# Scan stage: ten of sixteen units' drives on TensorE, B's rows transposed by TensorE, the gate one unit earlier

## The diff under test

The 16 places are given to the couples of states in a new order (`AT`). Five couples, that is ten places (1, 3, 5, 6, 8, 9, 11, 12, 14, 15), have their drives made by TensorE, one (13) by GpSimd and five by VectorE. The decays of TensorE's places have two buffers instead of one. The columns of B come as rows in one transfer and are transposed by TensorE into the free columns of `aux_ps`, from where ScalarE copies them. The gate of the pair before stands behind the second unit, not the third. The rows of u, dt and B are asked for two pairs ahead, inside the pair. ScalarE lays 40 diagonals in a pair instead of 32 and copies three rows of B instead of four.

```diff
@@ -794,24 +794,39 @@
     BLOCKS = PAIR // HALF
     PLACES = STATES
     LEAD = 4
-    EARLY = 3
-    ORDER = [m // 2 + (m % 2) * (STATES // 4) for m in range(STATES // 2)]
-    POOL_DRIVES = (6, 14)
-    PE_DRIVES = tuple(range(1, PLACES, 2))
-    DVE_DRIVES = [p for p in range(PLACES) if p not in POOL_DRIVES + PE_DRIVES]
+    EARLY = 2
+    AT = ((0, 2), (1, 3), (4, 7), (5, 6), (8, 9), (10, 13), (11, 12), (14, 15))
+    PE_COUPLES = (1, 3, 4, 6, 7)
+    B_COUPLES = (0, 2, 5)
+    FIRST_PE = 2 * len(B_COUPLES)
+    ON_PE = STATES - FIRST_PE
+    POOL_DRIVES = (13,)
+    PE_DRIVES = tuple(p for o in PE_COUPLES for p in AT[o])
+    OTHERS = [p for p in range(PLACES) if p not in PE_DRIVES]
+    DVE_DRIVES = [p for p in OTHERS if p not in POOL_DRIVES]
     NDVE, NPOOL, NPE = len(DVE_DRIVES), len(POOL_DRIVES), len(PE_DRIVES)
-    COUPLES = NPE // 2
+    COUPLES, NB = len(PE_COUPLES), len(B_COUPLES)
     LAYS = 2 * BLOCKS
-    LAG = 5
-    FIRST_PE = STATES // 2
+    LAID_FROM = 5
+    STEPS = COUPLES * LAYS // 2
+    DRIVEN_AT = {1: 5, 2: 6, 3: 8, 5: 9, 6: 11, 8: 12, 9: 14, 11: 15}
+    KEEP_B = {2: 1, 8: 2}
 
     def couple(p):
...
+    def first_state(o):
+
+        return 2 * B_COUPLES.index(o) if o in B_COUPLES else FIRST_PE + 2 * PE_COUPLES.index(o)
+
+    def lay_place(step):
+
+        return LAID_FROM + step * PLACES // STEPS
...
-        decay_sb = [sc.sb(f"decay_sb{j}", [P, PAIR]) for j in quarters]
-        kept_decay = [tile[:, :].rearrange("p (b t) -> p b t", b=2) for tile in decay_sb]
+        decay_sb = [[sc.sb(f"decay_sb{r}{j}", [P, PAIR]) for j in quarters] for r in range(2)]
+        kept_decay = [[tile[:, :].rearrange("p (b t) -> p b t", b=2) for tile in pair] for pair in decay_sb]
...
-        bT = [sc.sb(f"bT{s}", [P, BLOCKS, STATES - FIRST_PE]) for s in slots]
+        b_rows = [sc.sb(f"b_rows{s}", [STATES, PAIR]) for s in slots]
+        bT = [sc.sb(f"bT{s}", [P, BLOCKS, ON_PE]) for s in slots]
...
@@ -879,9 +896,11 @@
                                  ).then_inc(done, 16)
 
                 def load(t, s):
-                    n = number(t, s)
                     for tile, x in ((inner[s], U), (steps[s], DT)):
                         load_row(t, s, tile, x, ins_in[s])
+
+                def load_twice(t, s):
+                    n = number(t, s)
                     for i in range(2):
                         for j in quarters:
                             sp.dma_start(twice_dt[s][lanes[i], :, j, :],
@@ -890,10 +909,9 @@
 
                 def load_columns(t, s):
 
-                    for q in range(BLOCKS):
-                        move_rows(sp, bT[s][:, q, :],
-                                  rates[bass.ds(number(t, s), 1), FIRST_PE:, 0, q * HALF:(q + 1) * HALF]
-                                  .rearrange("a n t -> t (a n)"), bT_in[s], allow_slow_non_contiguous=True)
+                    sp.dma_start(b_rows[s][0:ON_PE, :],
+                                 rates[bass.ds(number(t, s), 1), FIRST_PE:, 0, :].rearrange("a n c -> (a n) c")
+                                 ).then_inc(b_rows_in[s], 16)
 
                 def spread_dtu(t, s):
 
@@ -907,8 +925,8 @@
                 def load_rates(t, s, o):
 
                     for i in range(2):
-                        n = 2 * ORDER[o] + i
-                        if o % 2:
+                        n = first_state(o) + i
+                        if o in PE_COUPLES:
                             sp.dma_start(bc[o][lanes[i], 1, :],
                                          rates[bass.ds(number(t, s), 1), n, 1, :].broadcast_to([D, PAIR])
                                          ).then_inc(bc_in[o], 16)
@@ -919,7 +937,7 @@
 
                 def refill(t, s, o):
 
-                    sp.wait_ge(parted, counted(t, s, o // 2 * 4 + 2 + o % 2) + 1)
+                    sp.wait_ge(parted, counted(t, s, AT[o][1]) + 1)
 
                     sp.sem_inc(asked, 1)
                     load_rates(*job_after(t, s), o)
@@ -930,45 +948,60 @@
                     move_rows(sp, mixed[bass.ds(number(t, s), 1)].rearrange("a t c -> (a t) c"), out_sb[s], out_sent[s])
 
                 def pair(t, s):
-                    final = is_job(t, s, PAIRS - 1)
+                    final, last_two = is_job(t, s, PAIRS - 1), is_job(t, s, PAIRS - 1) or is_job(t, s, PAIRS - 2)
                     if not is_job(t, s, 0):
 
                         if not final:
 
-                            sp.wait_ge(laid, number(t, s) * COUPLES * LAYS)
-                            sp.sem_inc(asked, 1)
-                            sp.wait_ge(y_ready, number(t, s) * KH)
-                            sp.sem_inc(asked, 1)
                             sp.wait_ge(decay_ready, number(t, s) * PLACES * 2)
                             sp.sem_inc(asked, 1)
-                            load_columns(*job_after(t, s))
-                            load(*job_after(t, s))
+                            load_twice(*job_after(t, s))
 
                         sp.wait_ge(gated_ready, number(t, s))
                         sp.sem_inc(asked, 1)
                         if not final:
                             load_row(*job_after(t, s), gates[1 - s], SZ, gates_in[1 - s])
-                    if not final:
-                        for o in range(len(ORDER)):
-                            if o == 2:
-                                spread_dtu(*job_after(t, s))
-                                if not is_job(t, s, 0):
-                                    store(*job_before(t, s))
-                            refill(t, s, o)
-                    else:
+                    if final:
                         store(*job_before(t, s))
+                        return
+                    for at, o in enumerate(sorted(range(len(AT)), key=lambda o: AT[o][1])):
+                        if at == 2:
+                            spread_dtu(*job_after(t, s))
+                            if not is_job(t, s, 0):
+                                store(*job_before(t, s))
+                        if at == 4 and not last_two:
+
+                            sp.wait_ge(columns_turned, number(t, s) + 1)
+                            sp.sem_inc(asked, 1)
+                            sp.wait_ge(y_ready, (number(t, s) + 1) * KH)
+                            sp.sem_inc(asked, 1)
+                            load_columns(t + 1, s)
+                            load(t + 1, s)
+                        refill(t, s, o)
+
+                def jobs():
+
+                    pair(0, 0)
+                    loops = (PAIRS - 4) // 2
+                    with sp.Fori(0, loops) as i:
+                        pair(i, 1)
+                        pair(i + 1, 0)
+                    for n in range(2 * loops + 1, PAIRS):
+                        pair(n // 2, n % 2)
 
                 load(0, 0)
                 load_columns(0, 0)
-                for o in range(len(ORDER)):
+                load_twice(0, 0)
+                for o in range(len(AT)):
                     load_rates(0, 0, o)
                     if o == 1:
                         spread_dtu(0, 0)
                 load_columns(0, 1)
                 load(0, 1)
+                load_twice(0, 1)
                 for s in slots:
                     load_row(0, s, gates[s], SZ, gates_in[s])
-                all_jobs(sp, PAIRS, pair)
+                jobs()
                 store(TURNS - 1, 1)
                 for s in slots:
                     sp.wait_ge(out_sent[s], MOVED * TURNS)
@@ -984,7 +1017,7 @@
                     pe.sem_inc(seen, 1)
                     for j in quarters:
                         last = pe.matmul(y_ps[lanes[j], half_of(p), 0:PAIR], fold[:, :], part[p % DEPTH][:, j, :],
-                                         start=False, stop=(p in (PLACES - 3, PLACES - 1)), skip_group_check=True)
+                                         start=False, stop=(p >= PLACES - 2), skip_group_check=True)
                     last.then_inc(summed, 1)
 
                 def project(t, s):
@@ -1004,9 +1037,23 @@
                                                  stop=(k == KH - 1))
                     last.then_inc(out_done, 1)
 
+                def turn_columns(t, s):
+
+                    pe.wait_ge(b_rows_in[s], (t + 1) * 16)
+                    if not is_job(t, s, 0):
+                        pe.wait_ge(turned_kept, number(t, s) * KH)
+                    pe.sem_inc(seen, 1)
+                    for q in range(BLOCKS):
+                        of = ROWS * D + q * ON_PE
+                        last = pe.transpose(aux_ps[0:HALF, of:of + ON_PE], b_rows[s][0:ON_PE, q * HALF:(q + 1) * HALF],
+                                            ident[0:ON_PE, 0:ON_PE])
+                    last.then_inc(columns_turned, 1)
+
                 def turn(t, s, k):
 
                     pe.wait_ge(dtu_ready, number(t, s) + 1)
+                    if k == 0:
+                        pe.wait_ge(columns_kept, number(t, s) + 1)
                     if k:
```

(112 more changed lines are left out.)

## The computation

```python
def step(h, inp):
    dt_t, B_t, C_t, u_t = inp
    dA = jnp.exp(dt_t[..., None] * A)
    h = dA * h + (dt_t * u_t)[..., None] * B_t[:, None, :]
    y = jnp.einsum('bds,bs->bd', h, C_t)
    return (h, y)
...
h0 = jnp.zeros((Bsz, di, D_STATE), x.dtype)
_, ys = jax.lax.scan(step, h0, (T(dt), T(Bm), T(Cm), T(u)))
y = jnp.swapaxes(ys, 0, 1) + D_param * u
y = y * _silu(z)
return jnp.einsum('ble,de->bld', y, out_proj_w)
```

## Baseline

| | |
|---|---|
| median of 3 runs | 3551.72 us (3545.43 to 3553.93) |
| the profiled execution's own time | 3546.25 us |
| its span in the trace | 3543.7 us |
| busy over the span | TensorE 84%, VectorE 71%, ScalarE 59%, GpSimd 58% |
| granted TensorE clock, mean | 0.934 |
| scan stage | from about 547 us to about 1922 us of the span |

### Profiler output for the unedited kernel

One profiled execution on the slowest core, in us unless ns is written; L12 is line 12 of the kernel. 1 busy time (PEld: TensorE's weight loads), 2 busy tenths in 40 slices (PEclk: granted clock), 3 DMA queues, 4 the chain that ended last, 5 costly groups with the idle time before them and its releaser, 6 DMA issues. The chain is left out here.

```text
span 3543.7 us, 87507 instructions
## 1 busy us (share of the span) xinstructions
PE 2968.0 (84%) x26826; PEld 1908.4 (54%) x26826; DVE 2504.9 (71%) x3668; ACT 2079.9 (59%) x4428; POOL 2053.7 (58%) x1279
## 2 busy tenths in 40 slices
PE   8968956778787777878775976999798985999999
PEld 4546644445444444544443764666576863555555
DVE  2447758999999999999996874444453355555665
ACT  2237867788788887888884753444343453343443
POOL 2228877999999999999997531222110121222222
PEclk9979978999999999999998967999898976999999
DMA  2225548666666666666662420101101123333332
GB/s 87 76 82 207 212 176 182 162 154 153 160 153 153 160 153 156 164 160 163 160 159 64 129 72 20 25 25 26 29 24 31 44 62 70 75 74 74 74 74 51
DMA packets 353388, 378.86 MB, mean 107 GB/s; under 512 B 192907, under 2 KB 310029, under 8 KB 349197
## 3 DMA queue, kind: packets, MB, share of 16 engines
q1 hardware_dynamic: 353292, 377.67, 41.7%
HBM read 261.21 MB, written 79.74 MB: 96 GB/s over the span
## 5 line engine op out<-in xcount | busy, mean ns | idle before, releaser
L1245 POOL TENSOR_TENSOR scan.part<-scan.state,scan.bc 128x992 f32<-128x992 f32 x512 | 1156.5, 2289 | 20.1 <-DVE scan.state L1197 19.5
L1031 PE MATMUL scan.drive_ps<-scan.diag,scan.dtuT 124*64 124x124 f32 x8192 | 541.3, 277 | 162.3 <-DVE scan.state L1197 143.7
L1031 PEld LDWEIGHTS scan.drive_ps<-scan.diag,scan.dtuT 124*64 124x64 f32 x8192 | 461.5, 139 | 344.8 <-issue 344.4
L986 PE MATMUL scan.y_ps<-scan.part,scan.fold 128*64 128x496 f32 x2048 | 517.7, 594 | 115.7 <-POOL scan.part L1245 115.3
L1197 DVE TENSOR_TENSOR_SCAN scan.state<-scan.decay_sb,scan.drive_ps 128x496 f32<-128x496 f32 x512 | 575.2, 1163 | 0.3 <-issue 0.3
L1081 ACT ACTIVATE scan.decay_sb<-scan.twice_dt,scan.a_neg 128x494 f32<-128x494 f32 x512 | 353.9, 704 | 168.7 <-DVE scan.state L1197 168.5
L1197 DVE TENSOR_TENSOR_SCAN scan.state<-scan.decay_ps,scan.drive 128x496 f32<-128x496 f32 x384 | 430.4, 1160 | 0.3 <-ACT scan.decay_ps L1081 0.3
L2688 POOL TENSOR_TENSOR moe2.accT<-moe2.accT,moe2.wy 128x256 f32<-128x256 f32 x217 | 157.5, 726 | 441.4 <-DVE moe2.wy L2655 441.4
L2612 ACT ACTIVATE moe2.hid<-moe2.hid_ps,moe2.b 128x256 f32<-128x256 f32 x496 | 208.3, 471 | 340.6 <-PE moe2.hid_ps L2561 340.6
L1081 ACT ACTIVATE scan.decay_ps<-scan.twice_dt,scan.a_neg 128x494 f32<-128x494 f32 x512 | 336.2, 665 | 58.8 <-DVE scan.state L1197 58.5
L1098 ACT ACTIVATE scan.diag<-keep.ident,scan.bT 124x124 f32<-124x124 f32 x1024 | 343.8, 384 | 36.8 <-DMA scan.bT<-rates 36.2
(11 more groups left out here) (292 smaller groups left out, 5001.3 us busy)
## 6 DMA issues: line engine op xcount, KB each, us to landing
scan.bc<-rates SPq DMA_DIRECT2D x256, 248.0 KB
spill<-min.kept SPq DMA_DIRECT2D x32, 992.0 KB, 3.9
scan.twice_dt<-spill SPq DMA_DIRECT2D x128, 248.0 KB, 6.1
scan.bc<-rates SPq DMA_DIRECT2D x256, 124.0 KB
scan.twice_dtu<-scan.dtu SPq DMA_DIRECT2D x128, 248.0 KB, 7.1
moe2.gates<-spread SPq DMA_DIRECT2D x62, 512.0 KB, 6.2
spill<-min.steps SPq DMA_DIRECT2D x32, 496.0 KB, 2.6
scan.inner<-spill SPq DMA_DIRECT2D x32, 496.0 KB, 3.6
```

Of the source, the lines that this page charges most:

```text
L986: last = pe.matmul(y_ps[lanes[j], half_of(p), 0:PAIR], fold[:, :], part[p % DEPTH][:, j, :], start=False, stop=(p in (PLACES - 3, PLACES - ...
L1031: last = pe.matmul(drive_ps[lanes[i], j, q * HALF:(q + 1) * HALF], dtuT[s][0:HALF, k, q, lanes[j]], diag[w][0:HALF, i, q, :], start=True, ...
L1245: pool.tensor_tensor(part[p % DEPTH][:, :, :], state[p % DEPTH][:, :, :], over_tiles(bc[o][:, 1, :], 2), ALU.mult).then_inc(parted, 1)
```

## A guess before measuring

GpSimd was taken to set the scan's period, narrowly ahead of VectorE; 41.85 us a pair, 0.95 less, saves 29 us over 31 pairs, plus 2 us from smaller transfers: from 3551.72 to 3521 us, range 3503 to 3546.

## On the chip

The edit hardly moved the run time (+0.27%).

The changed kernel takes 3555.93 us by the median (3545.76 to 3568.24) against 3546.23 us of the kernel before in the same measurement: ratio 1.0027, 95% interval 1.0018 to 1.0036. It is slower by about 0.3%, where 3521 us was forecast. The profiled execution is the longest of the 20 of the changed kernel (3568.24 us, span 3566.6 us), 12 us above the median, so its trace shows a larger loss than the median has. What sets the time of the shorter executions is not shown, as only this one was traced.

A forecast was written before the change was run, and what follows sets the result against it.

The forecast's parts named there:

- The step that failed: TensorE in the scan: two more drives of 2.14 us raise it from 33.7 to 38 us a pair of 41, not binding.
- two waits of known place: In the scan: VectorE's wait at place 12, about 0.3 us, and the earlier gate's wait for GpSimd's last weighing.
- The steady period: State-space scan: a pair takes 41.85 us, 0.95 less than 42.80.
- a chain through the earlier gate: Scan, place 3 onward: 15 products 33.8 us, last sum and hand-over 1.3, gate, two units and a drive 6.5: 41.6 us.
- The wait for the drive at place 12: Scan, TensorE's places 11 and 12 adjoin: the drive of 12 starts behind 11's first scan; VectorE waits about 0.3 us.
- The change's own worth: Whole scan: 29 us less over 31 pairs, perhaps 2 us more from smaller transfers, from 3551.72 to 3521 us.
- smaller transfers at the scan's start: Start of the scan: smaller transfers may give 2 us.
- The way to the other side: TensorE, over 90% full, falls behind or its clock is lowered: period near 43.3 us, 3568 us; slower given 0.09.

## Review

### Why the prediction was wrong

**The cause of the loss.** TensorE's loop over two pairs grew from 1545 to 1852 instructions and no longer stayed on the chip. At each of 14 jumps back TensorE waited 3.1 to 3.9 us, with a 16 KB packet of code coming in at the start of each wait, and then its granted clock stood at 0.50 (1.2 GHz) for 3 to 10 us. VectorE, waiting for drives, lost 1.3 to 4.1 us at each, 45.6 us in the profiled execution. This is shown from both sides. With the kernel before padded by empty instructions to 1833, nothing else changed, the time went up by 41 us (ratio 1.0121), with 129 packets of code fetched in 1280 us instead of 6; padded to 1673 it stayed at ratio 1.0002. With the changed kernel's loop written out, so that there is no jump back, the time fell from 3555.93 to 3530.78 us (from 1.0027 to 0.996 of the kernel before), and the clock rose from 0.96 to 1.00 with no less matrix work.

**The step that failed** is that on TensorE: that with two more drives it would be busy 38 of 41 us, would bind nowhere, and that only two waits of known place would cost time. The busy time was nearly right (177.16 of 200 us, 37 us of 41.9), but the sum had no term for the supply of instructions, which was free in the trace of before (6 packets of code on TensorE's queue in 1280 us). The term left out was 14 waits for code. How much they cost depends on what they trigger. In three of the turns the clock fell only about 2 us into the work behind the wait and stood at 0.50 for 3 to 4 us; there the pair lost 1.3 to 1.5 us. In the other eleven it fell by the end of the wait and stood at 0.50 for 7 to 10 us; there the pair lost 3.0 to 4.1 us. The waits themselves were of like length, 3.11 to 3.33 us in the three and 3.25 to 3.85 us in the eleven. By this comparison a wait alone cost 1.5 us at most, 21 us for 14 of them, and the larger part of the 45.6 us goes with the longer time at the lower clock.

**The steady period was right.** It was forecast as 41.85 us (42.80 us before) and was 41.8 to 42.0 us in every pair of the loop without a jump, 41.90 as a rule. The reason held too. One drive less on GpSimd and one less on VectorE leave a chain through the earlier gate: from the scan at place 3 over 15 products of GpSimd and the last sum, put at 35.1 us, and from the gate over two units and a drive back to that scan, put at 6.5 us. Two waits close the chain: GpSimd idles 0.88 us until the scan of place 3 is there, and VectorE idles 0.42 us at the gate until the last sum is.

```profile
997.25 2.31 POOL L1316 TENSOR_TENSOR scan.part<-scan.state,scan.bc 128x992 f32<-128x992 f32 x1 [0.88 <-DVE scan.state L1268]
```

From there to the gate at 1032.47 are 35.2 us, and from a gate to this product 6.7 us, which makes 41.9 where the sum had 41.6. The wait for the drive at place 12, right behind another of TensorE's units with no other work of VectorE between, was put at 0.3 us and was 0.17 us, as VectorE's timeline of the changed kernel shows. It does not lie in this chain, as GpSimd works there without a gap.

```profile
1016.80 2.27 DVE L1268 TENSOR_TENSOR_SCAN scan.state<-scan.decay_sb,scan.drive_ps 128x496 f32<-128x496 f32 x2 [0.17 <-PE scan.drive_ps L1079]
```

**The change's own worth was about right as well, but hidden.** It was put at 31 us, 29 of them from 31 pairs and 2 from smaller transfers at the scan's start. The 2 us did not come: VectorE's first drive of the scan starts at 547.08 us, after 547.36. With loops of like size on TensorE, the changed kernel (1852 instructions, ratio 1.0027 to the kernel before) stands against the padded one (1833, ratio 1.0121): 0.9907, 33 us less. With both loops written out it is 3530.78 against 3554.52 us, 24 us less. With four pairs a turn in both it is 3533.96 against 3569.4 us, 35 us less. In each of these comparisons both kernels also fetch code, and nothing shows that it costs them the same, so the three figures are estimates. The changed kernel with a loop small enough to be held was not tried.

**The way to the other side** that the prediction gave was a TensorE that is over 90% full and falls behind, or has its clock lowered, for 3568 us. The side and the symptom were right and the reason was not: load alone does neither, as the written-out loop shows (clock 1.00 over 1280 us with 12477 matmuls, against 0.99 with 10284 in the kernel before). It was given a chance of 0.09.

The Trainium skill bears on this in "Runtime: NRT & Kernel Launch", section "Instruction fetch mechanics": an engine's instructions are kept in a small memory, 2048 of them for TensorE, which is refilled in blocks of 16 KiB, and a taken branch whose target lies outside the current two blocks has to wait for a fetch. The trace agrees on the blocks (2.16 MB in 132 packets, 16.4 KB each) and on the wait at the jump (3.1 to 3.9 us). It does not agree on the two blocks, which are 512 instructions: loops of 1545 and 1673 were not fetched again (6 packets in 1280 us each). Nor was a loop safe for being under 2048: one of 1833 was fetched again. Here the measurement decides. The same section holds that fetching in a straight line is mostly hidden; written out, the kernel before was 0.21% slower, so here it was not wholly hidden.

### What to carry to other kernels

Count the instructions in the body of every hardware loop before and after a change, above all on TensorE, where each float32 matmul is four instructions; here 307 more of them took away more than the whole gain. In a trace, a wait of several us put down to "issue", always at the first work of a loop's turn, together with packets on the instruction queues while the loop turns, was code being loaded here. Before such a change is judged, its loop should be made to fit, or the kernel before padded to the same size, so that the work and the code are priced apart.

### What the runs showed of the hardware

- TensorE's code stays on the chip for a loop of 1673 instructions (6 packets in 1280 us) and not for one of 1833 (129 packets); where between the two the limit lies, and whether it moves with the loop's place in memory, was not tried.
- Code in a straight line is not free on TensorE: the kernel before, written out, lost about 9 us (ratio 1.0021), with waits of up to 5.41 us in the middle of TensorE's work. Where the loop can't be held, the straight form is still the better one (3530.78 against 3555.93 us).
- Empty semaphore increments cost TensorE nothing here: 128 more in a turn of the loop left the ratio at 1.0002.
- In the changed kernel each gap of 3 to 4 us on an otherwise busy TensorE came with a granted clock of 0.50, for 7 to 10 us in eleven of 14 cases and for 3 to 4 us in three; the longer time at 0.50 more than doubled the price of the gap (3.0 to 4.1 against 1.3 to 1.5 us).
- The clock also falls to 0.50 for 3 to 4 us now and then without such a gap, eight times between 600 and 1880 us of the kernel before, and the pairs there are no longer than the others.
- Queue q14 carried 77 packets of code in the changed kernel (7 before) and as many, 78, in its forms with another TensorE loop, so these belong to another engine; nothing in the time was seen to hang on them, and which engine it is stays open.
